# An LSTM step with its gates in separate PSUM banks, i gathered without a sum, and no loops

## The diff under test

- f, g, i and o have a PSUM bank each. f and g have three column sets per half (the three parts of the input, the first two also of h); one identity product puts all three in, and VectorE adds three columns instead of two.
- i is no longer summed: its parts are added up in the bank, as those of o were, by 12 products instead of 8, and ScalarE reads the bank. They come after all of f and g.
- g is no longer stored twice; its tanh is written to two places of the scan's input from a broadcast of its sum.
- tanh of f and tanh of o are written to PSUM, and the sum of g lies in PSUM beside tanh of c. Carry and tanh of i count on one semaphore, tanh of c and the opened o on another.
- ScalarE, not VectorE, adds the bias to the input products, a chunk each second step. VectorE cuts them in halves of 8 steps.
- No engine has a loop: all 1024 steps are written out.

```diff
+        f_ps, g_ps = (a[:, 0:M * X_PARTS * B].rearrange("p (m s b) -> p m s b", m=M, s=X_PARTS)
+                      for a in (f_bank, g_bank))
+        i_ps, o_ps = (a[:, 0:M * B].rearrange("p (m j b) -> p m j b", m=M, j=1) for a in (i_bank, o_bank))
+        f_sum, tanh_f, tanh_o = (f_sum_bank[:, n * N:(n + 1) * N] for n in range(3))
+        tanh_c, g_sum = (tanh_c_bank[:, n * N:(n + 1) * N] for n in range(2))
...
+            def one_part(ps, w, g, part, stop=False, halves=range(M)):
+                for k in halves:
                     for m in range(M):
+                        mm = pe.matmul(ps[:, m, 0], w_tile(w, m, g, k), h_parts[:, k, part],
+                                       start=False, stop=(stop and k == M - 1), skip_group_check=True)
...
                 pe.wait_ge(f_sum_done, t + 1)
-                put_f(r_next, u_next, True)
+                put_beside(f_ps, F, u_next, True)
+                pe.wait_ge(g_sum_done, t + 1)
+                put_beside(g_ps, G, u_next, True)
...
-                pe.wait_ge(gi_sum_done, t + 1)
-                put_gi(r_next, u_next, True)
+                pe.wait_ge(cell_in_done, 2 * (t + 1))
+                put_one(i_ps, I, u_next, True)
                 pe.wait_ge(tanh_o_done, t + 1)
-                put_o(r_next, u_next, True)
+                put_one(o_ps, O, u_next, True)
                 pe.wait_ge(h_hi_done, t + 1)
-                low_weights(F)
-                low_weights(G)
-                low_weights(I, range(1))
+                low_weights(f_ps, F)
+                low_weights(g_ps, G)
+                one_part(i_ps, w_hi, I, 0, halves=range(1))
                 pe.wait_ge(h_lo_done, t + 1)
-                high_weights(F).then_inc(f_done, 1)
-                low_weights(I, range(1, M))
-                high_weights(G)
-                high_weights(I).then_inc(gi_done, 1)
-                o_weights().then_inc(o_done, 1)
+                both_parts(f_ps, F).then_inc(f_done, 1)
+                both_parts(g_ps, G).then_inc(g_done, 1)
+                one_part(i_ps, w_hi, I, 0, halves=range(1, M))
+                one_part(i_ps, w_lo, I, 0)
+                one_part(i_ps, w_hi, I, 1, True).then_inc(i_done, 1)
+                one_part(o_ps, w_hi, O, 0)
+                one_part(o_ps, w_lo, O, 0)
+                one_part(o_ps, w_hi, O, 1, True).then_inc(o_done, 1)
...
-            with pe.Fori(0, R - AHEAD) as r:
-                for u in range(U):
-                    step(r, u, True)
-            for t in range((R - AHEAD) * U, T - 1):
-                step(t // U, t % U, False)
+            for t in range(T - 1):
+                step(t // U, t % U, t < (R - AHEAD) * U)
...
+                act.activation(scan_g, g_sum.unsqueeze(2).to_broadcast(scan_g.shape), ACT.Tanh, scale=unscale_reg)\
+                   .then_inc(tanh_g_done, 1)
+                act.wait_ge(i_done, t + 1)
+                act.activation(scan_i, i_ps.rearrange("p m j b -> p (m j b)"), ACT.Tanh, scale=unscale_reg)\
+                   .then_inc(cell_in_done, 1)
                 act.wait_ge(o_done, t + 1)
+                act.wait_ge(cell_in_done, 2 * (t + 1))
+                act.activation(tanh_o, o_ps.rearrange("p m j b -> p (m j b)"), ACT.Tanh, scale=unscale_reg)\
+                   .then_inc(tanh_o_done, 1)
...
-            with act.Fori(0, R) as r:
-                for u in range(U):
-                    gate_tanhs(r * U + u)
-                    cell_tanh(r * U + u)
+            for t in range(T):
+                if t >= KD and t % KD == 0 and t // KD <= C * (R - AHEAD):
+                    input_sums(t // KD - 1)
+                gate_tanhs(t)
+                cell_tanh(t)
...
-            def add_gi(t):
-                dve.wait_ge(gi_done, t + 1)
-                dve.tensor_reduce(gi_sum.rearrange("p m j b -> p (m j) b"),
-                                  gi_ps.rearrange("p m j s b -> p (m j) b s"),
-                                  AX.X, ALU.add).then_inc(gi_sum_done, 1)
+            def add_g(t):
+                dve.wait_ge(g_done, t + 1)
+                dve.tensor_reduce(g_sum.rearrange("p (m b) -> p m b", b=B), g_ps.rearrange("p m s b -> p m b s"),
+                                  AX.X, ALU.add).then_inc(g_sum_done, 1)
```

More of the change, by code:

```diff
@@ L16 @@
 U = 16
+HALF = U // 2
 AHEAD = 2
@@ L21 @@
 O, F, G, I = range(4)
-G_AGAIN = 4
-SLOTS = 5
+SLOTS = 4
 H_BITS = 14
@@ L64, in lstm_residual @@
         unscale = sb("unscale", [P, 1])
-        xw_sb = sb("xw_sb", [P, R, M, SLOTS, U, X_PARTS, B], BF16)
-        xw_whole = sb("xw_whole", [P, C, U, B])
-        xw_left = sb("xw_left", [P, C, U, B])
+        xw_sb = sb("xw_sb", [P, M, 2, SLOTS, HALF, X_PARTS, B], BF16)
+        xw_whole = sb("xw_whole", [P, R, 2, C, HALF * B])
+        xw_left = sb("xw_left", [P, C, HALF, B])
         ident = sb("ident", [P, P], BF16)
@@ L81, in lstm_residual @@
         f_bank = bank("f_ps")
-        gi_bank = bank("gi_ps")
+        g_bank = bank("g_ps")
+        i_bank = bank("i_ps")
         o_bank = bank("o_ps")
         f_sum_bank = bank("f_sum_ps")
-        gi_sum_bank = bank("gi_sum_ps")
         c_bank = bank("c_ps")
@@ L101, in lstm_residual @@
         scan_plus = scan_flat[:, 1::2]
-        scan_gig = scan_in[:].rearrange("p n e s -> p n (e s)")[:, :, 1:4]
+        scan_g = scan_in[:].rearrange("p n e s -> p n (e s)")[:, :, 1:4:2]
+        scan_i = scan_flat[:, 2::6]
         scan_carry = scan_flat[:, 5::6]
@@ L124, in lstm_residual @@
         xw_whole_done = sem("xw_whole_done")
+        xw_read = sem("xw_read")
         xw_part0_done = sem("xw_part0_done")
@@ L127, in lstm_residual @@
         xw_part1_done = sem("xw_part1_done")
-        xw_part2_done = sem("xw_part2_done")
         xw_cut = sem("xw_cut")
         f_done = sem("f_done")
-        gi_done = sem("gi_done")
+        g_done = sem("g_done")
+        i_done = sem("i_done")
         o_done = sem("o_done")
         f_sum_done = sem("f_sum_done")
-        gi_sum_done = sem("gi_sum_done")
+        g_sum_done = sem("g_sum_done")
         tanh_f_done = sem("tanh_f_done")
-        tanh_gi_done = sem("tanh_gi_done")
+        tanh_g_done = sem("tanh_g_done")
+        cell_in_done = sem("cell_in_done")
         tanh_o_done = sem("tanh_o_done")
-        carry_done = sem("carry_done")
         c_done = sem("c_done")
         c_half_done = sem("c_half_done")
-        o_gate_done = sem("o_gate_done")
-        tanh_c_done = sem("tanh_c_done")
+        h_in_done = sem("h_in_done")
         h_hi_done = sem("h_hi_done")
@@ L182, in w_tile, with put_beside @@
             return w[:, k, at:at + P]
[L184 to L190, removed]
         @block.tensor
         def _(pe):
[L194 to L209, removed]
+            def put_beside(ps, g, u, start):
+                return pe.matmul(ps.rearrange("p m s b -> p m (s b)"), ident[:],
+                                 xw_sb[:, :, u // HALF, g, u % HALF].rearrange("p m s b -> p m (s b)"),
+                                 start=start, stop=not start, skip_group_check=True)
@@ L210, in put_o, with put_one, low_weights @@
+            def put_one(ps, g, u, start):
                 for part in range(X_PARTS):
-                    mm = pe.matmul(o_ps, ident[:], xw_sb[:, r, :, O:O + 1, u, part], start=(start and part == 0),
+                    mm = pe.matmul(ps, ident[:], xw_sb[:, :, u // HALF, g:g + 1, u % HALF, part], start=(start and part == 0),
                                    stop=(not start and part == X_PARTS - 1), skip_group_check=True)
                 return mm
-            def low_weights(g, halves=range(M)):
+            def low_weights(ps, g):
+                for k in range(M):
+                    for m in range(M):
+                        pe.matmul(ps[:, m, 0], w_tile(w_lo, m, g, k), h_parts[:, k, 0],
+                                  start=False, stop=False, skip_group_check=True)
@@ L216, in low_weights, with both_parts @@
+            def both_parts(ps, g):
+                for k in range(M):
+                    for m in range(M):
+                        mm = pe.matmul(ps[:, m, 0:2].rearrange("p s b -> p (s b)"), w_tile(w_hi, m, g, k),
+                                       h_parts[:, k].rearrange("p s b -> p (s b)"),
+                                       start=False, stop=(k == M - 1), skip_group_check=True)
+                return mm
+            def one_part(ps, w, g, part, stop=False, halves=range(M)):
                 for k in halves:
@@ L246, in step @@
                 t = r * U + u
-                r_next, u_next = r + (u + 1) // U, (u + 1) % U
-                if u == U - 1:
-                    pe.wait_ge(xw_cut, r + 2)
+                u_next = (u + 1) % U
+                if u_next % HALF == 0:
+                    pe.wait_ge(xw_cut, 2 * r + u // HALF + 2)
                 pe.wait_ge(f_sum_done, t + 1)
-                put_f(r_next, u_next, True)
+                put_beside(f_ps, F, u_next, True)
+                pe.wait_ge(g_sum_done, t + 1)
@@ L252, in step @@
```

(163 more changed lines are left out.)

15 lines of the change are left out of this document (1 added, 14 removed).

## The program it belongs to

```python
xW = jnp.einsum('ntd,dg->ntg', x, Wx) + b
c0 = jnp.zeros_like(h0)
def step(carry, xw_t):
    prev_h, prev_c = carry
    a = xw_t + prev_h @ Wh
    i = jax.nn.sigmoid(a[:, :Hdim])
    f = jax.nn.sigmoid(a[:, Hdim:2 * Hdim])
    o = jax.nn.sigmoid(a[:, 2 * Hdim:3 * Hdim])
    g = jnp.tanh(a[:, 3 * Hdim:])
    next_c = f * prev_c + i * g
    next_h = o * jnp.tanh(next_c)
    return ((next_h, next_c), next_h)
_, hs = jax.lax.scan(step, (h0, c0), jnp.swapaxes(xW, 0, 1))
return x + jnp.swapaxes(hs, 0, 1)
```

## The kernel as it stood

| | |
|---|---|
| time, median of 3 runs | 1998.55 us (1995.73 to 1999.82) |
| the profiled execution | 2002.13 us, span 2000.3 us |
| PE, PEld (weight loads) busy | 1962.6 us (98%), 1854.6 us (93%) |
| VectorE (DVE) busy | 1369.5 us (68%), 9747 instructions |
| ScalarE (ACT) busy | 617.5 us (31%), 4099 instructions |
| granted TensorE clock | 1.0 |

### Profiler output for the unedited kernel

The page is one execution under the profiler, slowest core; times in us unless marked ns, Lnnn a source line. Parts: engine busy times, 40 slices in busy tenths (PEclk is TensorE's granted clock), DMA queues, the critical chain, the costliest instruction groups (busy, mean ns, idle before and its releaser), DMA issues.

```text
span 2000.3 us, 119054 instructions
## 1 busy us (share of the span) xinstructions
PE 1962.6 (98%) x46044; PEld 1854.6 (93%) x46044; DVE 1369.5 (68%) x9747; ACT 617.5 (31%) x4099; POOL 5.1 (0%) x8
## 2 busy tenths in 40 slices
PE   7999999999999999999999999999999999999997
PEld 7999999999999999999999999999999999999986
DVE  5666666666666666666666666666666666666666
ACT  2333333333333333333333333333333333333332
POOL 1000000000000000000000000000000000000000
DMA  2000000000000000000000000000000000000000
GB/s 86 0 0 0 0 0 0 0 0 0 0 0 0 0 0 0 0 0 0 0 21 0 0 0 0 0 0 0 0 0 10 0 0 0 0 0 0 0 10 5
DMA packets 1719, 6.63 MB, mean 3 GB/s; under 512 B 416, under 2 KB 672, under 8 KB 1568
## 3 DMA queue, kind: packets, MB, share of 16 engines
q1 hardware_dynamic: 1696, 6.30, 0.8%
HBM read 4.20 MB, written 2.10 MB: 3 GB/s over the span
## 4 chain that ended last, share of the span: by engine, by line
PE 96%; issue 1%; DVE 1%; ACT 1%; POOLq 0%; DMA 0%; SPq 0%; POOL 0%; DVEq 0%
PE xw_ps L241 24%; PE o_ps L235 16%; PE f_ps L219 13%; PE gi_ps L227 11%; PE gi_ps L219 11%; PE o_ps L211 9%; PE f_ps L227 6%; PE f_ps L200 3%; PE f_ps L197 2%; PE gi_ps L197 1%; PE gi_ps L200 1%; POOLq L43 0%; DMA wh_sb<-w_h 0%; DVE c_ps L450 0%; DVE gi_sum_ps L436 0%
## 5 line engine op out<-in xcount | busy, mean ns | idle before, releaser
L241 PE MATMUL xw_ps<-x_sb,wx_sb 128*128 (+1 forms) x2016 | 618.9, 402 | 11.4 <-DVE wx_sb L338 6.7
L241 PEld LDWEIGHTS xw_ps<-x_sb,wx_sb 128*128 128x128 f32 x2016 | 520.8, 320 | 17.8 <-DVE wx_sb L338 6.7
L317 ACT ACTIVATE tanh_f<-f_sum_ps 128x4 f32<-128x4 f32 x1024 | 177.4, 173 | 1076.6 <-DVE f_sum_ps L431 1076.6
L219 PE MATMUL gi_ps<-h_parts,w_lo 128*128 128x4 f16 x8184 | 469.2, 166 | 0.0
L219 PEld LDWEIGHTS gi_ps<-h_parts,w_lo 128*128 128x128 f16 x8184 | 376.4, 104 | 0.0
L227 PE MATMUL gi_ps<-h_parts,w_hi 128*128 128x8 f16 x8184 | 360.8, 167 | 0.0
L235 PE MATMUL o_ps<-h_parts,w_hi 128*128 128x2 f16 x8184 | 359.8, 165 | 0.0
L211 PE MATMUL o_ps<-xw_sb,ident 128*128 (+1 forms) x3072 | 338.3, 177 | 2.5
L431 DVE TENSOR_REDUCE f_sum_ps<-f_ps 128x4 f32<-128x8 f32 x1024 | 178.6, 174 | 204.2 <-PE f_ps L227 180.6
L227 PEld LDWEIGHTS gi_ps<-h_parts,w_hi 128*128 128x128 f16 x8184 | 297.4, 104 | 0.0
L235 PEld LDWEIGHTS o_ps<-h_parts,w_hi 128*128 128x128 f16 x8184 | 297.4, 104 | 0.0
(11 more groups left out here) (57 smaller groups left out, 2658.4 us busy)
## 6 DMA issues: line engine op xcount, KB each, us to landing
x_sb<-x_p SPq DMA_DIRECT2D x1, 1984.0 KB, 11.1
wx_sb<-w_x SPq DMA_DIRECT2D x1, 1024.0 KB, 4.9
wh_sb<-w_h SPq DMA_DIRECT2D x1, 1024.0 KB, 6.7
out_p<-out_sb SPq DMA_DIRECT2D x1, 1020.0 KB, 4.0
out_p<-out_sb SPq DMA_DIRECT2D x1, 512.0 KB, 2.7
out_p<-out_sb SPq DMA_DIRECT2D x1, 448.0 KB, 2.5
out_p<-out_sb SPq DMA_DIRECT2D x1, 68.0 KB, 1.6
x_sb<-x_p SPq DMA_DIRECT2D x1, 64.0 KB, 4.7
```

The costliest lines, as they stand in the source:

```text
L219: pe.matmul(out, w_tile(w_lo, m, g, k), h_parts[:, k, 0:1].to_broadcast(out.shape), start=False, stop=False, skip_group_check=True)
L241: return pe.matmul(xw_ps[:, chunk * n * B:(chunk + 1) * n * B], w_tile(wx_sb, m, g, k), x_sb[:, ts, k, :], start=(k == 0), stop=(k == KD - 1))
L317: act.activation(tanh_f[:], f_sum, ACT.Tanh, scale=unscale_reg).then_inc(tanh_f_done, 1)
```

## A guess before measuring

It took one round of dependent work, 1.91 us between roundings of h, as the bound. Shorter steps (46 us) plus dropped loop bubbles (18 us) took 64 us off 1998.55: 1935 us, 1908 to 1970 in 8 of 10 cases.

## Timing with the edit

New time over old: 0.9713, so faster.

The changed kernel takes 1940.18 us (median of 4 runs, 1940.01 to 1940.62); the kernel before took 1997.24 us beside it (1995.73 to 1999.82). The ratio is 0.9713, 95% interval 0.9697 to 0.9730: 57 us, or 2.9%, less.

What follows compares the result with a forecast made beforehand.

Steps and rivals of the forecast that it cites:

- The step, forecast 0.045 us shorter: Dependent round from one rounding of h to the next: 1.865 to 1.87 us instead of 1.91 us.
- 0.027 us a product and 0.20 us from the last product to the next engine: TensorE's issue interval per product, and the delay before the engine behind it starts, both read from the old step.
- That o would end last: Tanh and opening of o put h's rounding at 1002.58 to 1002.59, not 1002.63; only 0.045 of 0.09 us left.
- That TensorE was nearly the bound: TensorE's weights and one more identity product were to give about 1002.78, where h wants 1002.79.
- the 0.68 us from the weights of the input product to those by h: TensorE's time between these weights behind a loop turn, where h was early; used to place TensorE's readiness.
- The loops, forecast 18 us: Second term: a bubble at each loop turn, some 18 us in all, which straight code should drop.
- the strongest way to the other side: Straight code's instructions late by 0.25 us every second step: 128 us back, 2060 us; slower overall had chance 0.09.
- The sum, 64 us: Total saving for the kernel: 1024 x 0.045 = 46 us plus 18 us, off 1998.55 us.
- both terms: The shorter usual step, 46 us over 1024 steps, and the loop-turn bubbles, 18 us.

## Looking back

### Why the time came out close to the prediction, and where its steps were off

The main cause of the 57 us is a shorter step, 1.867 us instead of 1.911 us, 45 us by the traces: the bank of i goes straight into its tanh, and the sum on VectorE between the two is off the path. The rest, 16 us by the traces, is long steps that are gone, most of them (14 us) behind the turns of TensorE's loop.

**The step, forecast 0.045 us shorter, was 0.044 us shorter.** The forecast took 0.027 us a product and 0.20 us from the last product to the next engine. Two of i's 12 products come ahead of those by the high weights of f, so 18 products stand between these and tanh of i, and 30 before tanh of o. With these figures tanh of i was to start 0.71 us after the first high weights of f and tanh of o 1.00 us after them; they start at 0.70 and 1.00 us. In the kernel before it was 0.80 us (i with f's partner g) and 0.89 us. So the cell's branch won 0.10 us and the branch of o lost 0.11 us, and as o had some slack (it was open at 1002.48 where the rounding of h began at 1002.63), less than half of the win is left. With i summed again and tanh of o kept out of the way, the step was 1.893 us: i without a sum is worth 0.026 us a step, 27 us by the traces and 21 to 24 us by the ratios to the kernel before. The remaining 0.018 us between 1.893 and 1.911 us is not isolated by a run; the durations account for it. The joint sum of g and i took 191 ns and their joint tanh 183 ns, the sum of i alone 179 ns and its tanh 177 ns in that run, together 18 ns less.

**That o would end last: right.** It was said that the opened o would let h be rounded at 1002.58 to 1002.59 of the old step, later than the cell would. In the changed kernel o is open 0.05 us after tanh of c has ended. Writing tanh of o to SBUF instead of PSUM made tanh and opening 23 ns longer and the step 22 ns (1963.5 us against a before of 2003.2 us, by the ratios 18 us more than the changed kernel). Where the cell's branch is last, this would have cost nothing. The page "ScalarE: Activation LUTs" of the Trainium skill, section "Step-by-step: what each stage is for", says that PSUM is the quicker destination for ScalarE if there is a choice; the trace agrees, 158 ns to PSUM against 174 ns to SBUF.

**That TensorE was nearly the bound: mis-sized.** The forecast saw it within 0.01 us of h. It is not the bound: with four products of o left out, 0.11 us of its work, the step fell by 0.024 us only, and the 31 last steps of the changed kernel, which have no input product on TensorE, take 1.867 us as the others do. How far it is from it the traces tell. Behind a turn of the old kernel's loop TensorE itself was late:

```profile
1012.50 0.27 PEld L211 LDWEIGHTS o_ps<-xw_sb,ident 128*128 128x128 bf16 x3
```

The first load by h follows at 1012.67; the last of these three started 0.015 us before it (median of 61 turns). In the changed kernel it starts 0.159 us before it in the usual step, so TensorE has an estimated 0.14 us to spare. The term that was off is the 0.68 us from the weights of the input product to those by h, which came from a kernel with a loop on TensorE: with that loop alone written out in the old kernel, TensorE's work in this stretch became 0.14 us shorter. What the forecast did not see lies beside it: tanh of o also waits for the carry (f times the old cell) and tanh of i, because it writes the PSUM bank that the carry reads. In the changed kernel this wait lets go about 0.03 us before o's products do (left without four of them, tanh of o moved up by 0.03 us and stopped), so it cost nothing. With i summed again it did hold: 2007.8 us with the wait, 1965.0 us without (befores 2003.2 and 2001.0 us), 0.039 us a step. The Trainium skill, "PSUM — Partial Sum Buffer", section "PSUM bank collisions raise a hardware error", says that two engines must not be at one bank and quadrant at once. By that rule the wait is needed; no run here shows such a collision.

**The loops, forecast 18 us, gave 16 us.** Long steps cost 18.5 us before and 2.6 us after. With TensorE's loop alone written out in the old kernel, the 2.136 us step behind each turn became a usual one, and the kernel took 13.9 us less. The forecast's words "straight code should drop it" hold for this kernel and not in general: the old kernel with all three loops written out won only 9.4 us, as 43 steps were late by up to 0.36 us, 9 us in all, each by a late VectorE instruction. This was the danger that the forecast named as the strongest way to the other side, at 128 us; it came, at 2.6 us here. "Runtime: NRT & Kernel Launch" of the Trainium skill, section "Instruction fetch mechanics", says that a taken branch outside the instruction window stalls the engine and that straight code streams with its cost mostly hidden. The runs agree that the turn costs, 0.225 us for TensorE; what straight code costs differs from kernel to kernel, 2.6 us in one and 9 us in the other.

The sum, 64 us, was 7 us over the measured 57 us. The traces give 61 to 62 us: about 2 us are the late steps that straight code brought. The other 5 us are that the profiled execution of before, from which both terms were read, was that much slower than the median.

### What to carry to other kernels

- In a chain of dependent steps, write down for each branch when it is ready, counted from one common event. Shortening one branch by adding work to an engine that feeds another gives only the rest of the other's slack: here 0.10 us won on one and 0.11 us lost on the other left 0.044 us. Compare the kernel's busy shares only after that.
- Moving a small result to PSUM makes it quicker by some 15 ns, but where another engine reads that bank it brought a wait, worth 0.039 us a step in one variant. Look where that wait would end before the move; a bank or tile of its own may be worth more.
- Write out the loop of the engine whose turn lies on the path, here TensorE, and measure the others one at a time: straight code has late steps of its own.

### What the runs showed of the hardware

The late steps of straight code are regular. In the changed kernel they lie 59, 59, 59 and 79 steps apart, a pattern that repeats every 256 steps, and in 15 of them ScalarE is late though its input is there. In this one tanh of o comes at 626.99, 0.55 us after the start of tanh of i, instead of 0.30 us:

```profile
626.44 0.17 ACT L309 ACTIVATE scan_in<-i_ps 128x4 f32<-128x4 f32 x1
626.99 0.16 ACT L314 ACTIVATE f_sum_ps<-o_ps 128x4 f32<-128x4 f32 x1 [0.38 <-PE o_ps L218]
627.06 0.15 ACT L319 ACTIVATE tanh_c_ps<-c_ps 128x4 f32<-128x4 f32 x1
```

In the traces these steps go with the queues that bring instructions. Two of them moved more after the change than before. Before:

```profile
q8 instruction: 17, 0.28, 0.1%
q14 instruction: 6, 0.05, 0.0%
```

After:

```profile
q8 instruction: 400, 6.55, 1.4%
q14 instruction: 129, 1.06, 0.2%
```

With TensorE's loop alone written out in the old kernel, q8 already moved 5.90 MB and q14 still 0.05 MB, and no new late step came. With all three written out q14 moved 1.02 MB, and the 43 late steps were there. In the changed kernel each of the 15 late starts of ScalarE is followed, 0.63 to 0.74 us after it, by the start of an 8 KB packet on q14, and in the old kernel with no loops so is each of the 43 late starts of VectorE, 0.65 to 0.93 us after it. Even the old kernel as it was has two such steps, among its last 32, where VectorE's code is written out, and such a packet starts 0.66 and 0.70 us behind each late start.

That late instructions make these steps is argued from this, not shown: most of the 8 KB packets on q14, 134 in the changed kernel, come without a late step. The run with i summed and tanh of o in SBUF also had no loop and moved 1.06 MB on q14, and it had one long step in 1024, the second; it has one wait fewer a step on ScalarE. The three other variants of the changed kernel keep that wait and have the same 15 late steps. Why it is spared is open, and so is why VectorE is late in the straight old kernel and ScalarE in the changed one.
